# Linear attention and feed-forward block: tile 0 normalised on ScalarE, first loads split in two, the load queue held until weight block 0 has landed

## The edit

ScalarE no longer rounds weight block 0 first: it normalises tile 0, with a scale and a bias that GpSimd computes (minus mean times inverse deviation), and then rounds block 0 in two halves around the rounding of tile 0. Tile 0 and weight block 0 are each loaded in two loads; the statistics of tile 0 are taken by halves. The epsilon of the variance is no longer added by an instruction of its own: each row of statistics has a further constant entry that carries it. Tile 1 is normalised, transposed and rounded in two pieces, its rounding on VectorE; its transposed copy lies half a PSUM bank further on. The ramp reads one element broadcast, so that only 128x1 is set to one ahead of it, and the ramp products between the transposes are gone but for one of 128 columns. SyncE waits for weight block 0 before it issues block 1 and all that follows; tile 3 goes ahead of block 2, block 3 ahead of the vectors. TensorE takes block 0's low-by-high products before block 1. The programs of the engines are plain calls instead of functions under the block construct.

```diff
@@ -102,10 +102,11 @@
         minus_half = sb("minus_half", [P, TILES])
-        stats = sb("stats", [P, TILES, 6])
+        stats = sb("stats", [P, TILES, 15])
         mean_rstd = sb("mean_rstd", [P, HEAD])
...
         carry = sb("carry", [P, CB, 2])
+        shift = sb("shift", [P, 1])
         den = sb("den", [P, BLK])
@@ -117,14 +118,16 @@
         vec_loaded, vec_ready = sem("vec_loaded"), sem("vec_ready")
-        tile_mean, tile_rstd, tile_norm, tile_T = sem("tile_mean"), sem("tile_rstd"), sem("tile_norm"), sem("tile_T")
-        tile_var, ramp_ready = sem("tile_var"), sem("ramp_ready")
+        tile_rstd, tile_norm, tile_T = sem("tile_rstd"), sem("tile_norm"), sem("tile_T")
+        tile0_shift, tile0_norm = sem("tile0_shift"), sem("tile0_norm")
+        tok0_first, stats0_first = sem("tok0_first"), sem("stats0_first")
+        tile_var, ramp_ready, tile1_hi = sem("tile_var"), sem("ramp_ready"), sem("tile1_hi")
         w_loaded = [sem(f"w_loaded{n}") for n in range(len(W_BATCHES))]
-        w_hi_ready, w_lo_pool, w_lo_dve = sem("w_hi_ready"), sem("w_lo_pool"), sem("w_lo_dve")
+        w_hi_ready, w_lo_pool, w_lo_dve, w0_lo_first, w0_hi_first, w0_loaded_first = sem("w_hi_ready"), sem("w_lo_pool"), sem("w_lo_dve"), sem("w0_lo_first"), sem("w0_hi_first"), sem("w0_loaded_first")
...
         xt_loaded = [sem("xt_loaded0"), sem("xt_loaded1")]
-        stats_done, mean_done, var_done = sem("stats_done"), sem("mean_done"), sem("var_done")
+        stats_done, var_done = sem("stats_done"), sem("var_done")
         rstd_done, stat_T = sem("rstd_done"), sem("stat_T")
@@ -180,7 +183,12 @@
-            return psum[:, FIRST + t].rearrange("p (c k) -> p c k", k=P)
+            start = (FIRST + t) * G + (HALF if t == 1 else 0)
+            return psum[:].rearrange("p b g -> p (b g)")[:, start:start + G].rearrange("p (c k) -> p c k", k=P)
+        PIECES = [(0, 0, CB), (1, 0, CB // 2), (1, CB // 2, CB), (2, 0, CB), (3, 0, CB)]
+        FIRST_PIECES = 3
...
@@ -226,15 +231,20 @@
-            load_tile(0, 0)
+            sp.dma_start(res[:, 0, 0:HALF], tok_rows[0][:, 0, 0:HALF]).then_inc(tok0_first, 16)
+            sp.dma_start(res[:, 0, HALF:G], tok_rows[0][:, 0, HALF:G]).then_inc(tok_loaded[0], 16)
             load_tile(0, 1)
-            load_weights(0)
+            first_channels, last_channels = slice(0, CB // 2), slice(CB // 2, CB)
+            sp.dma_start(w_raw[:, 0, first_channels], weights[0][:, first_channels]).then_inc(w0_loaded_first, 16)
+            sp.dma_start(w_raw[:, 0, last_channels], weights[0][:, last_channels]).then_inc(w_loaded[0], 16)
+            sp.wait_ge(w_loaded[0], 16)
             load_weights(1)
             load_tile(0, 2)
+            load_tile(0, 3)
             load_weights(2)
-            load_tile(0, 3)
+            load_weights(3)
             sp.dma_start(vecs[:], vectors).then_inc(vec_loaded, 16)
-            load_weights(3)
             for b in range(4, len(W_BATCHES)):
...
@@ -340,17 +355,21 @@
             pool.memset(carry[:], 0.0)
+            pool.memset(stats[:, :, 12:14], 0.0)
+            pool.memset(stats[:, :, 14:15], C * LN_EPS)
             pool.memset(mean_rstd[:], 0.0).then_inc(consts_ready, 1)
...
             tile_inverse(0)
+            pool.wait_ge(tile_rstd, 1)
+            pool.tensor_scalar(shift[:], mean_rstd[:, 0:1], rstd_col[:, 0:1], -1.0, ALU.mult, ALU.mult).then_inc(tile0_shift, 1)
             tile_inverse(1)
-            pool.wait_ge(tile_norm, 2)
-            w_low(0)
+            pool.wait_ge(tile_norm, FIRST_PIECES - 1)
+            w0_low_by_halves()
             w_low(1)
...
             tile_inverse(3)
-            pool.wait_ge(tile_norm, TILES)
+            pool.wait_ge(tile_norm, len(PIECES) - 1)
             for n in range(2, 6):
@@ -432,13 +451,24 @@
-        @block.scalar
-        def _(act):
+        def scalar_program(act):
             def w_high(n):
...
+            def w0_high_by_halves_first():
+                act.wait_ge(w0_loaded_first, 16)
+                act.activation(w_hi[:, 0, 0:CB // 2], w_raw[:, 0, 0:CB // 2], ACT.Copy).then_inc(w0_hi_first, 1)
+            def w0_high_by_halves_second():
+                act.wait_ge(w_loaded[0], 16)
+                act.activation(w_hi[:, 0, CB // 2:CB], w_raw[:, 0, CB // 2:CB], ACT.Copy).then_inc(w_hi_ready, 1)
+            def tile0_normalise():
+                act.wait_ge(tile0_shift, 1)
+                act.activation(res[:, 0], res[:, 0], ACT.Identity, bias=shift[:], scale=rstd_col[:, 0:1]).then_inc(tile0_norm, 1)
@@ -494,8 +524,9 @@
             def tile_high(t):
-                act.wait_ge(tile_T, t + 1)
-                round_hi(tile_of(s_pair(0)[0], t), x_T(t)).then_inc(xs_hi_done, 1)
+                act.wait_ge(tile_T, t + 1 if t == 0 else t + 2)
+                round_hi(tile_of(s_pair(0)[0], t), x_T(t)).then_inc(xs_hi_done, 2 if t == 0 else 1)
@@ -545,13 +576,17 @@
-            w_high(0)
+            act.wait_ge(consts_ready, 1)
+            act.activation(rden[:, 0:1], ones[:], ACT.Copy)
+            tile0_normalise()
+            w0_high_by_halves_first()
             tile_high(0)
-            tile_high(1)
+            w0_high_by_halves_second()
             w_high(1)
-            w_high(2)
             tile_copy(0)
             tile_copy(1)
+            w_high(2)
             w_high(3)
@@ -684,35 +719,47 @@
-        @block.vector
-        def _(dve):
+        def vector_program(dve):
             def tile_stats(g, t):
                 dve.wait_ge(tok_loaded[t], 16 * (g + 1))
-                dve.bn_stats(stats[:, t], res[:, t]).then_inc(stats_done, 1)
+                dve.bn_stats(stats[:, t, 6:12], res[:, t]).then_inc(stats_done, 1)
...
+                entries = stats[:, t, 6:15]
+                if g == 0 and t == 0:
+                    dve.wait_ge(stats0_first, 1)
+                    entries = stats[:, t]
                 to = mean_rstd[:, 0:2 * TILES].rearrange("p (s t) -> p t s", t=TILES)[:, t]
-                return dve.bn_aggr(to, stats[:, t])
-            def tile_epsilon(t):
-                dve.wait_ge(tile_mean, t + 1)
-                dve.tensor_scalar(rstd_col[:, t:t + 1], rstd_col[:, t:t + 1], LN_EPS, None, ALU.add).then_inc(tile_var, 1)
-            def tile_normalise(t):
+                return dve.bn_aggr(to, entries)
+            def normalise_piece(n):
+                t, first, end = PIECES[n]
+                x = res[:, t, first * P:end * P]
                 dve.wait_ge(tile_rstd, t + 1)
-                dve.tensor_scalar(res[:, t], res[:, t], mean_rstd[:, t:t + 1], mean_rstd[:, TILES + t:TILES + t + 1],
+                dve.tensor_scalar(x, x, mean_rstd[:, t:t + 1], mean_rstd[:, TILES + t:TILES + t + 1],
                                   ALU.subtract, ALU.mult).then_inc(tile_norm, 1)
+            def tile1_high(n):
+                _, first, end = PIECES[n]
+                dve.wait_ge(tile_T, n + 1)
+                dve.tensor_copy(tile_of(s_pair(0)[0], 1)[:, first:end], x_T(1)[:, first:end]).then_inc(tile1_hi, 1)
...
                 hi, lo = s_pair(0)
-                dve.wait_ge(xs_hi_done, t + 1)
+                if t == 1:
+                    dve.wait_ge(tile1_hi, 2)
+                else:
+                    dve.wait_ge(xs_hi_done, t + 1)
                 dve.tensor_tensor(tile_of(lo, t), x_T(t), tile_of(hi, t).bitcast(F32), ALU.subtract).then_inc(xs_lo_done, 1)
...
                 if t == 0 and g == 1:
-                    dve.wait_ge(tile_norm, TILES)
+                    dve.wait_ge(tile0_norm, 1)
+                    dve.wait_ge(tile_norm, len(PIECES) - 1)
                 elif t == 0:
...
@@ -806,26 +851,31 @@
-            dve.memset(ka_hi[:, 0].bitcast(F32), 1.0).then_inc(ramp_ready, 1)
+            dve.memset(ka_hi[:, 0, 0:1].bitcast(F32), 1.0).then_inc(ramp_ready, 1)
             dve.wait_ge(consts_ready, 1)
...
                 tile_stats(0, t)
-                aggregate(0, t).then_inc(tile_mean, 1)
-                tile_epsilon(t)
-            tile_moments(0)
+                aggregate(0, t).then_inc(tile_var, 1)
+            dve.wait_ge(tok0_first, 16)
+            dve.bn_stats(stats[:, 0, 0:6], res[:, 0, 0:HALF]).then_inc(stats0_first, 1)
+            dve.wait_ge(tok_loaded[0], 16)
+            dve.bn_stats(stats[:, 0, 6:12], res[:, 0, HALF:G]).then_inc(stats_done, 1)
+            aggregate(0, 0).then_inc(tile_var, 1)
             tile_moments(1)
-            tile_normalise(0)
-            tile_normalise(1)
+            for n in range(1, FIRST_PIECES):
+                normalise_piece(n)
+            tile1_high(1)
+            tile1_high(2)
             tile_low(0)
...
             tile_moments(3)
-            tile_normalise(2)
+            normalise_piece(3)
             dve.wait_ge(vec_loaded, 16)
...
             dve.tensor_scalar(vecs[:, 0:2 * CB], vecs[:, 0:2 * CB], scale_b, None, ALU.mult).then_inc(vec_ready, 1)
-            tile_normalise(3)
+            normalise_piece(4)
             tile_low(2)
...
@@ -965,17 +1014,24 @@
```

(74 more changed lines are left out.)

## What the kernel has to compute

```python
def _layernorm(x, axis=-1, eps=1e-05):
    m = jnp.mean(x, axis=axis, keepdims=True)
    v = jnp.var(x, axis=axis, keepdims=True)
    return (x - m) / jnp.sqrt(v + eps)
...
# attention: x (8, 2048, 512), 16 heads of 32
qkv = jnp.einsum('btc,ec->bte', x, Wqkv) + bqkv
q, k, v = jnp.split(qkv, 3, axis=-1)
...
q = jax.nn.elu(q) + 1.0
k = jax.nn.elu(k) + 1.0
kv = k * v
k_cumsum = jnp.cumsum(k, axis=1)
kv_cumsum = jnp.cumsum(kv, axis=1)
denom = jnp.einsum('bthd,bthd->bth', q, k_cumsum)
denom = jnp.clip(denom, EPS, None)[..., None]
y = q * kv_cumsum / denom
return jnp.einsum('btc,ec->bte', y, Wproj) + bproj
...
# feed-forward
x_prev = jnp.concatenate([jnp.zeros((B, 1, C), x.dtype), x[:, :-1, :]], axis=1)
xr = mu_r * x + (1.0 - mu_r) * x_prev
xk = mu_k * x + (1.0 - mu_k) * x_prev
r = jax.nn.sigmoid(jnp.einsum('btc,dc->btd', xr, W_r))
k = jnp.einsum('btc,dc->btd', xk, W_k)
k_act = jnp.square(jax.nn.relu(k))
out = r * jnp.einsum('btc,dc->btd', k_act, W_v)
...
xn = _layernorm(x, axis=-1)
x = x + attn(xn) + ffn(xn)
```

## Baseline

| | before |
|---|---|
| time, median of 3 runs | 320.86 us (320.54 to 321.19) |
| profiled execution, span of the slowest core | 318.7 us (all cores 317.8 to 318.7) |
| PE busy | 313.9 us (99%), 1427 matmuls |
| weight load (PEld) busy | 261.4 us (82%) |
| VectorE (DVE) busy | 199.7 us (63%) |
| ScalarE (ACT) busy | 171.1 us (54%) |
| GpSimd (POOL) busy | 197.6 us (62%) |
| chain that ended last | PE 98% |
| granted TensorE clock, mean | 0.999 to 1.000 on every core |

### Profiler output for the unedited kernel

One profiled execution on the slowest core, in us unless ns is written; L12 is line 12 of the kernel. 1 busy time (PEld: TensorE's weight loads), 2 busy tenths in 40 slices (PEclk: granted clock), 3 DMA queues, 4 the chain that ended last, 5 costly groups with the idle time before them and its releaser, 6 DMA issues.

```text
span 318.7 us, 3985 instructions; the slowest of 8 cores (317.8 to 318.7 us)
## 1 busy us (share of the span) xinstructions
PE 313.9 (99%) x1427; PEld 261.4 (82%) x1427; DVE 199.7 (63%) x295; ACT 171.1 (54%) x279; POOL 197.6 (62%) x180
## 2 busy tenths in 40 slices
PE   8999999999999999999999999999999999999996
PEld 6898888888888888888888888888888888888885
DVE  4749987999455947795215785687423574775022
ACT  2699988665524697428114479544602459832100
POOL 3759999999943497356921189654870338747310
PEclk9999999999999999999999999999999999999999
DMA  6999131500115060400024042050025000000002
GB/s 182 310 293 344 61 97 39 176 24 0 66 70 130 2 194 4 119 15 0 35 99 132 2 127 71 0 134 1 1 88 169 8 1 2 0 0 0 2 33 99
DMA packets 11475, 24.92 MB, mean 78 GB/s; under 512 B 1216, under 2 KB 1472, under 8 KB 10944
## 3 DMA queue, kind: packets, MB, share of 16 engines
q1 hardware_dynamic: 11456, 24.67, 24.9%
HBM read 20.46 MB, written 4.21 MB: 77 GB/s over the span
## 4 chain that ended last, share of the span: by engine, by line
PE 98%; DVE 0%; ACT 0%; issue 0%
PE psum L964 30%; PE psum L963 30%; PE psum L965 30%; PE psum L985 4%; PE psum L970 2%; PE psum L979 1%; PE psum L1052 0%; PE psum L1051 0%; PE psum L1050 0%; ACT pair_hi L444 0%; DVE ka_hi L809 0%; DVE res L932 0%
## 5 line engine op out<-in xcount | busy, mean ns | idle before, releaser
L963 PE MATMUL psum<-pair_hi,w_hi 128*128 128x512 f32 x304 | 118.3, 389 | 0.0
L964 PE MATMUL psum<-pair_lo,w_hi 128*128 128x512 f32 x304 | 118.3, 389 | 0.0
L965 PE MATMUL psum<-pair_hi,w_lo 128*128 128x512 f32 x304 | 118.3, 389 | 0.0
L963 PEld LDWEIGHTS psum<-pair_hi,w_hi 128*128 128x128 f32 x304 | 57.1, 188 | 12.1 <-POOL pair_lo L276 0.2
L965 PEld LDWEIGHTS psum<-pair_hi,w_lo 128*128 128x128 f32 x304 | 57.1, 188 | 11.9
L964 PEld LDWEIGHTS psum<-pair_lo,w_hi 128*128 128x128 f32 x304 | 57.1, 188 | 11.7
L523 ACT ACTIVATE ex<-psum,vecs 128x512 f32<-128x512 f32 x32 | 24.8, 774 | 55.1 <-PE psum L965 55.1
L276 POOL TENSOR_TENSOR pair_lo<-pair_raw,pair_hi 128x512 fp32r<-128x512 f32 x32 | 41.3, 1313 | 7.7 <-ACT pair_hi L444 7.7
L775 DVE TENSOR_TENSOR_SCAN y_raw<-ones,carry,psum 128x512 f32<-128x512 f32 x32 | 39.2, 1268 | 0.6
L755 DVE SCALAR_TENSOR_TENSOR pair_raw<-xn,vecs,psum 128x512 f32<-128x512 f32 x32 | 23.6, 744 | 20.0 <-ACT psum L469 9.3
L324 POOL TENSOR_TENSOR y_raw<-y_raw,qq 128x512 f32<-128x512 f32 x16 | 21.0, 1314 | 20.4 <-DVE qq L782 19.4
(11 more groups left out here) (78 smaller groups left out, 491.1 us busy)
## 6 DMA issues: line engine op xcount, KB each, us to landing
res<-x_tok SPq DMA_DIRECT2D x16, 256.0 KB, 4.6
res<-x_t SPq DMA_DIRECT2D x4, 1024.0 KB, 5.7
out_t<-res SPq DMA_DIRECT2D x15, 256.0 KB, 2.1
w_raw<-weights SPq DMA_DIRECT2D x3, 1024.0 KB, 12.8
w_raw<-weights SPq DMA_DIRECT2D x2, 1536.0 KB, 21.1
xn<-x_t SPq DMA_DIRECT2D x6, 512.0 KB, 6.2
rows<-stat_rows SPq DMA_DIRECT2D x3, 512.0 KB, 5.0
w_raw<-weights SPq DMA_DIRECT2D x4, 256.0 KB, 5.9
```

The costliest lines, as they stand in the source:

```text
L963: pe.matmul(to, w_hi[:, n, c], hi[:, c], start=(c == 0), stop=False)
L964: pe.matmul(to, w_hi[:, n, c], lo[:, c], start=False, stop=False)
L965: return pe.matmul(to, w_lo[:, n, c], hi[:, c], start=False, stop=(c == CB - 1))
```

## A guess before measuring

TensorE was taken to bound the kernel, busy 99% of the span. First product -1.3 us, gaps +0.4 and block construct -0.1 gave about -1.0, so 319.8 us, range 319.0 to 320.8.

## Timing with the edit

New time over old: 1.0118, so slower.

| | before | changed |
|---|---|---|
| time, median | 320.86 us (3 runs), 321.02 us with the runs beside the changed kernel | 324.58 us (324.41 to 325.62, 6 runs) |
| ratio changed / before | | 1.0118, 95% interval 1.0095 to 1.0141 |
| profiled execution, span of the slowest core | 318.7 us | 322.9 us (time of that execution 324.58) |
| spans of the eight cores | 317.8 to 318.7 us | 320.8 to 322.9 us |
| PE busy, matmuls | 313.9 us, 1427 | 315.5 us, 1425 |

The change makes the kernel 1.2% slower, where 0.3% faster was forecast.

What follows compares the result with a forecast made beforehand.

Steps and rivals of the forecast that it cites:

- 0.3 to 0.6 us of gaps: TensorE's start: idle from block 1 landing near 9 us, block 0's low part on GpSimd, and block 2 behind ScalarE's copies.
- the first product 1.3 us earlier: TensorE's start: first real product near 7.8 us instead of 9.15, through earlier tile 0 normalisation and tile 1 rounded on VectorE.
- The block construct, put at 0.1 us: Engine programs: plain calls instead of functions under the block construct, claimed to gain about 0.1 us.
- The rival: Start: held queue brings block 1 at 10.5 us or later, TensorE idles 1.5 to 2 us, time 321.6 us; slower 0.09.

## Looking back

### Why the prediction was wrong

**The main cause.** SyncE's wait for weight block 0 makes nearly the whole loss. It moves the issue of block 1 from 2.1 us to 6.9 us and everything behind it by 4 to 5 us, and it brings block 0 no earlier: its second half landed at 6.92 us on the mean of the eight cores with the wait, and at 6.90 and 6.92 in two executions without it. With the wait alone taken out of the changed kernel, the 16 high-by-high products that open the second half of the first jobs, behind all waits of the start, came at 14.8 us instead of 18.4, as before the change (14.8), and on the four cores whose mean clock was 0.986 or above the spans averaged those of the kernel before (320.5 us both). With the wait alone put into the kernel before, those spans were 322.8 us, 2.3 us longer, and the slowest of the four 323.7 us instead of 320.8.

A smaller cause is the load of tile 0 in two parts. With the wait alone taken out, the slowest of the four cores was still 321.6 us, 0.8 us above the kernel before; with tile 0 back in one load as well it was 319.9, 0.8 us below.

**The step that failed first: 0.3 to 0.6 us of gaps.** The prediction let block 1 land 2.9 us after its issue, the time of the very first load, and took small gaps for the rest. For block 1 that length was right: issued at 6.82 us, rounded from 9.38. (The issue itself was forecast at 5.5 to 6.2 us, though the rows of before had block 0 in use only from 6.82 on; it came at 6.75 to 7.27 on the eight cores.) But block 2 was the fourth load behind the wait, and took 6.57 us from 8.14 to 14.71. The core's loads moved 131 to 264 GB/s from 9 to 15 us, and 227 to 389 in the same stretch before. Loads issued behind it, one of them of 1 MB, were under way at the same time. TensorE waited 0.72 us for block 1 and 3.20 us for block 2 on the slowest core. A latency read on an empty queue was used for a full one, and only for the first of the loads that the wait delays. The page before had the longer one, as the median of its four weight blocks of 256 KB from issue to landing; the second line is the changed kernel's, blocks 1 to 3:

```profile
w_raw<-weights SPq DMA_DIRECT2D x4, 256.0 KB, 5.9
```

```profile
w_raw<-weights SPq DMA_DIRECT2D x3, 256.0 KB, 6.6
```

An estimate from it: block 2 issued at 8.1 us lands at 14.0, and TensorE, which before began the products of block 2 at 12.16 us, has to wait.

The Trainium skill, page "DMA: Bandwidth & Descriptors", section "Rules for kernel authors", advises, for overlapping loads with compute, to issue a load early and to wait on its semaphore late; the runs agree, with 2.3 us lost where loads were issued late in the kernel before.

**The step that was not in the sum: the clock.** After 3 us without a matmul the granted clock of the slowest core stood at 0.50 for some 3 us, and the stretch from tile 2's transposes to the 16 products took 3.31 us instead of 1.93, so 1.4 us more. In the profiled execution cores 0, 5 and 6 idled 2.6 to 3.2 us at a stretch and fell to 0.50 behind it; cores 3, 4 and 7 idled up to 1.9 us at a stretch and stayed at 1.00. Over the six executions of the changed kernel, the 20 core spans with a clock of 1.000 average 321.3 us, the 25 with 0.994 or 0.995 322.1 and the 3 with 0.989 322.6; in all six the slowest core, which sets the time, was one of the 28. With 8 products of ones put in the gap the long stretch was gone on all cores (1.8 to 2.1 us), which supports this and does not weigh it exactly, as block 2 also landed 0.7 us sooner in that execution. The length of one idle stretch does not tell where the clock falls: with block 2 issued ahead of tile 3 it fell on one core behind an idle stretch of 1.2 us, and core 3 of the changed kernel kept 1.00 behind one of 1.9 us.

The Trainium skill, page "TensorE: Matmul & The Clock Gate", section "What's actually happening", has the throttled clock as the default, released by activity; the trace agrees, with 0.50 behind the idle stretch and 1.00 again from 20 us on.

**The step that held on one core only: the first product 1.3 us earlier.** On the core whose rows the prediction used it came at 7.86 us instead of 9.15, as forecast. On the average of the cores it came at 8.93 instead of 8.90. Tile 0 in two loads makes tile 1 the third load issued, and its statistics started at 4.7 to 6.6 us, waiting for the load on all eight cores, where before they began at 4.5 to 5.3 without a wait. With tile 0 back in one load (and no wait of SyncE) none of the cores waited for tile 1. The late tile has a second effect: the stretch after the ramp runs thin, and on some cores the clock falls to 0.50 there, from 10 to 12 us on core 2 of the changed kernel. The 13 of 36 spans that were 1.8 us longer with the wait taken out, at a mean clock of 0.986 instead of 0.991, fit this: by an estimate, 0.005 less over 320 us is what some 3 us at half the clock make. Where the clock fell in them no trace shows. With tile 0 in one load none of 24 was among them.

**The block construct, put at 0.1 us.** From the start of VectorE's last instruction to the end of the span it was 2.6 to 2.9 us on every core and is 2.2 to 2.4. With the wait alone in the kernel before, block construct kept, it is 2.6 to 2.9. This fits a gain of some 0.4 us from leaving the construct, which was not tried alone.

**The rival.** Named was a held queue that brings block 1 at 10.5 us or later and makes TensorE idle for 1.5 to 2 us, with a time of 321.6 us. The mechanism was right and came true with block 2 instead of block 1; its price was low by half, without the clock, and a slower kernel was given a chance of only 0.09. What the trace of before offered for it was the length of the queue: the load of block 1 had 4.7 us less to arrive, and loads of this size took 5.9 us.

**The sum, as measured on the slowest core.** First product -1.3 us; from there to the 16 products 6.1 us longer (3.9 of waits for blocks 1 and 2, 1.4 of low clock, 0.8 not taken apart); the 294 us behind unchanged; tail -0.6. That is +4.2 us in the span and +3.7 in the time.

### What to carry to other kernels

An order to hold back a queue must be priced with all loads behind it, the last ones above all, and only pays if the load that it protects lands earlier; here it landed at 6.9 us with the order and without it. Where TensorE may idle for microseconds near the start, reckon with a stretch at half the clock behind the gap; here it cost the slowest core 1.4 us. And read the start on all cores: one core's rows told a gain of 1.3 us that the other seven did not have on the average.

### What the runs showed of the hardware

- Splitting the first load of 256 KB in two of 128 KB brought its first half some 0.4 us sooner (its statistics started at 3.31 us on the average of the cores instead of 3.74) and the next tile later, though the bytes ahead of it were the same: it landed at 5.78 us on the average instead of 4.27, and on one chip at 5.32 with the split and 4.34 without.
- In the kernel before, a core's loads ran at 223 to 373 GB/s from 3 to 4 us and then fell, to 109 GB/s or less on four of the eight cores, from 4 to 5 us; with the split loads the fall came from 3 to 4 us (23 to 199 GB/s), ahead of tile 1; with tile 0 whole again it was 209 to 351 GB/s from 3 to 4 us. What pauses the loads there stays open.
- In the kernel before, loads of 256 KB issued one behind the other took longer from issue to landing the later they were issued: 2.9 us for the first, 4.8 for the third, 6.0 for the fifth and 7.0 for the seventh, on the average of the cores.
- With the granted clock shown as 1.00, the ramp's twelve matmuls of 512 columns took some 0.43 us each (the twelfth weight load of the changed kernel ended 4.77 us after the first began), against 0.23 later. So the record of the clock does not show the low rate at the very start.
